# Mixture of experts over sorted rows: 31 blocks of 128 rows in place of all experts over all rows

### What does this kernel compute?

```python
scores = jax.nn.sigmoid(x @ router_w.T)                      # 512 x 16
_, topk_idx = jax.lax.top_k(scores + e_bias[None, :], 4)
topk_w = jnp.take_along_axis(scores, topk_idx, axis=1)
topk_w = topk_w / (topk_w.sum(axis=-1, keepdims=True) + 1e-20)
combine = jnp.zeros((T, E), x.dtype).at[jnp.arange(T)[:, None], topk_idx].add(topk_w)
def step(acc, xs):
    gu_w, d_w, c = xs                                        # 768 x 1024, 1024 x 384
    g, u = jnp.split(x @ gu_w.T, 2, axis=1)
    y = jax.nn.silu(g) * u @ d_w.T
    return (acc + c[:, None] * y, None)
routed, _ = jax.lax.scan(step, jnp.zeros_like(x), (gate_up_proj, down_proj, combine.T))
shared = jax.nn.silu(x @ shared_gate_w.T) * (x @ shared_up_w.T) @ shared_down_w.T
return x + routed + shared
```

### What does the change do?

Each token's four choices are given places in an array of rows sorted by expert, every expert's rows padded to a multiple of 128; this takes at most 31 blocks. The rows are written there by 16 indirect DMAs (512 KB each), a table in SBUF tells the expert of each block, and SyncE loads the weights of every block by that table (four pieces of 768 KB for gate and up, three of 512 KB for down). The shared expert runs first, as four rounds of 128 tokens each. In a round the 128 rows are the stationary side, with 48 matmuls of 384 columns for gate and up and 18 of 512 for down; the rows and the products are turned by TensorE transposes. Each block's output is stored to DRAM, and 16 indirect DMAs gather it at the end, where VectorE weighs and adds it. The padded array is cleared during cross attention by 31 stores of 512 KB. `r["places"]` is a chain of some 15 small VectorE operations, `split_gu` and `split_dn` split one piece, `rows_high` and `rows_low` split half a block of turned rows.

```diff
+                    if STEPS <= g < STEPS + BLOCKS:
+                        sp.dma_start(keep["xs_dram"][(g - STEPS) * P:(g - STEPS + 1) * P, :], zero[:]).then_inc(cleared, 16)
...
+BLOCKS = TOK * TOP // P + E * (P - 1) // P
+LOADS = BLOCKS + 1
+ROUNDS = TM + BLOCKS
...
+        def load_of(i):
+            return max(0, i - TM + 1)
...
-                with sp.Fori(1, N) as e:
-                    for i in range(IK):
-                        sp.wait_ge(lo_gu[i], e)
-                        load_gu(e, i)
-                    sp.wait_ge(lo_dn, e)
-                    load_dn(e)
+                def load_gu(q, e):
+                    src = io["gate_up"][bass.ds(e, 1), :, q * GK:(q + 1) * GK, :].rearrange("o p k n -> p (o k n)")
+                    return sp.dma_start(gu_raw[q], src)
+                def load_dn(j, e):
+                    src = io["down"][bass.ds(e, 1), :, j, :].rearrange("o p n -> p (o n)")
+                    return sp.dma_start(dn_raw[j], src)
+                r["load"](sp)
+                for q in range(2):
+                    sp.sem_inc(in_gu[q], 16)
+                for q in range(2, GP):
+                    load_gu(q, E).then_inc(in_gu[q], 16)
+                for j in range(IK):
+                    load_dn(j, E).then_inc(in_dn[j], 16)
+                sp.wait_ge(r["table_ready"], 1)
+                with sp.Fori(0, BLOCKS) as b:
+                    which = sp.value_load(r["expert"][0:1, bass.ds(b, 1)], min_val=0, max_val=E - 1)
+                    for q in range(GP):
+                        sp.wait_ge(lo_gu[q], b + 1)
+                        load_gu(q, which).then_inc(in_gu[q], 16)
+                    for j in range(IK):
+                        sp.wait_ge(lo_dn[j], b + 1)
+                        load_dn(j, which).then_inc(in_dn[j], 16)
...
+                def load_x(b):
+                    if b >= 2:
+                        pool.wait_ge(x_turned, 2 * (b - 1))
+                    nc.gpsimd.dma_start(x_in[b % 2], keep["xs_dram"][b * P:(b + 1) * P, :]).then_inc(in_x[b % 2], 16)
+                def store_y(b):
+                    pool.wait_ge(y_copied, 2 * b + 2)
+                    nc.gpsimd.dma_start(keep["ys_dram"][b * P:(b + 1) * P, :], y_out[b % 2]).then_inc(y_stored[b % 2], 16)
+                r["constants"](pool)
+                pool.wait_ge(r["place_ready"], 1)
+                for n in range(TOP * TM):
+                    nc.gpsimd.indirect_dma_start(keep["xs_dram"], bass.IndirectOffsetOnAxis(ap=r["place"][:, n:n + 1], axis=0),
+                                                 xn[:, n % TM, :], None).then_inc(scattered, 16)
+                pool.wait_ge(scattered, 16 * TOP * TM)
+                AHEAD = 5
+                for b in range(AHEAD):
+                    load_x(b)
+                for b in range(BLOCKS):
+                    store_y(b)
+                    if b + AHEAD < BLOCKS:
+                        load_x(b + AHEAD)
+                for b in range(2):
+                    pool.wait_ge(y_stored[b], 16 * ((BLOCKS + 1 - b) // 2))
+                for m in range(TM):
+                    for j in range(TOP):
+                        n = TOP * m + j
+                        if n >= len(gathered):
+                            pool.wait_ge(x_done, n - len(gathered) + 1)
+                        nc.gpsimd.indirect_dma_start(gathered[n % len(gathered)], None, keep["ys_dram"],
+                                                     bass.IndirectOffsetOnAxis(ap=r["place"][:, j * TM + m:j * TM + m + 1], axis=0)).then_inc(in_y[m], 16)
...
+                def copy_y(b):
+                    act.wait_ge(y_banked, TM + b + 1)
+                    if b >= 2:
+                        act.wait_ge(y_stored[b % 2], 16 * (b // 2))
+                    for h in range(2):
+                        nc.scalar.activation(y_out[b % 2][:, h * 512:(h + 1) * 512], y[h][:], ACT.Copy).then_inc(y_copied, 1)
...
+                for i in range(ROUNDS + 2):
+                    if i - 2 >= TM:
+                        copy_y(i - 2 - TM)
+                    if TM <= i - 1 < ROUNDS:
+                        for j in range(IK):
+                            split_dn(load_of(i - 1), j)
+                    more = TM <= i + 1 < ROUNDS
+                    if more:
+                        split_gu(load_of(i + 1), 0)
+                        split_gu(load_of(i + 1), 1)
+                        rows_high(i + 1 - TM, 0)
+                    if 0 <= i - 1 < ROUNDS:
+                        act.wait_ge(h_turned, i)
+                        nc.scalar.activation(ht_hi[:, :, :].rearrange("p k n -> p (k n)"), h_bank[:], ACT.Copy).then_inc(ht_hi_ready, 1)
+                    if more:
+                        split_gu(load_of(i + 1), 2)
+                        split_gu(load_of(i + 1), 3)
+                        rows_high(i + 1 - TM, 1)
+                    if i < ROUNDS:
+                        if i < TM - 1:
+                            act.wait_ge(gu_banked, i + 1)
+                        else:
+                            act.wait_ge(used_gu[GP - 1], load_of(i) + 1)
+                        if i >= 1:
+                            act.wait_ge(h_ready, i)
+                        nc.scalar.activation(silu[:], gate[i % 2][:], ACT.Silu).then_inc(silu_ready, 1)
...
+                for i in range(ROUNDS + 2):
+                    if 0 <= i - 2 < TM:
+                        add_shared(i - 2)
+                    if TM <= i - 1 < ROUNDS:
+                        for j in range(IK):
+                            split_dn(load_of(i - 1), j)
+                    if i == 2:
+                        r["places"](dve)
+                    more = TM <= i + 1 < ROUNDS
+                    if more:
+                        split_gu(load_of(i + 1), 0)
+                        split_gu(load_of(i + 1), 1)
+                        rows_low(i + 1 - TM, 0)
+                    if 0 <= i - 1 < ROUNDS:
+                        dve.wait_ge(ht_hi_ready, i)
+                        nc.vector.tensor_tensor(ht_lo[:, :, :].rearrange("p k n -> p (k n)"), h_bank[:], ht_hi[:, :, :].rearrange("p k n -> p (k n)").bitcast(F32),
+                                                ALU.subtract).then_inc(ht_lo_ready, 1)
+                    if more:
+                        split_gu(load_of(i + 1), 2)
+                        split_gu(load_of(i + 1), 3)
+                        rows_low(i + 1 - TM, 1)
+                    if i < ROUNDS:
+                        dve.wait_ge(silu_ready, i + 1)
+                        if i >= 1:
+                            dve.wait_ge(h_turned, i)
+                        nc.vector.tensor_tensor(h_f[:], up[i % 2][:], silu[:], ALU.mult).then_inc(h_ready, 1)
+                    if i == 1:
+                        r["weigh"](dve)
+                for m in range(TM):
+                    dve.wait_ge(in_y[m], 16 * TOP)
+                    for j in range(TOP):
+                        n = TOP * m + j
+                        if n >= 1:
+                            dve.wait_ge(x_done, n)
+                        else:
+                            dve.wait_ge(y_shared, 2 * TM)
+                        nc.vector.scalar_tensor_tensor(out=x[:, m, :], in0=gathered[n % len(gathered)], scalar=r["weight"][:, j * TM + m:j * TM + m + 1],
+                                                       in1=x[:, m, :], op0=ALU.mult, op1=ALU.add).then_inc(x_done, 1)
...
+                def gate_up(i, half):
+                    b, l = i - TM, load_of(i)
+                    for q in (2 * half, 2 * half + 1):
+                        pe.wait_ge(lo_gu[q], l + 1)
+                        if b >= 0 and q % 2 == 0:
+                            pe.wait_ge(x_lo, 2 * b + half + 1)
+                        if q == 0 and i >= 2:
+                            pe.wait_ge(h_ready, i - 1)
+                        for k in range(q * GK, (q + 1) * GK):
+                            hi = bx_hi[:, k * P:(k + 1) * P] if b >= 0 else keep["xt_hi"][:, k, i * P:(i + 1) * P]
+                            lo = bx_lo[:, k * P:(k + 1) * P] if b >= 0 else keep["xt_lo"][:, k, i * P:(i + 1) * P]
+                            for a, (rows, w) in enumerate([(hi, gu_hi), (hi, gu_lo), (lo, gu_hi)]):
+                                for s, bank in enumerate((gate[i % 2], up[i % 2])):
+                                    last = nc.tensor.matmul(bank[:], rows, w[:, k, s, :], start=(k == 0 and a == 0), stop=(k == DK - 1 and a == 2), skip_group_check=True)
+                        if i >= TM - 1:
+                            last.then_inc(used_gu[q], 1)
+                        elif q == GP - 1:
+                            last.then_inc(gu_banked, 1)
...
+                def down(i):
+                    l = load_of(i)
+                    pe.wait_ge(ht_lo_ready, i + 1)
+                    if 1 <= i <= TM:
+                        pe.wait_ge(y_shared, 2 * i)
+                    if i > TM:
+                        pe.wait_ge(y_copied, 2 * (i - TM))
```

(224 more changed lines are left out.)

160 lines of the change are left out of this document (61 added, 99 removed).

### What did one profiled run look like?

The page is one execution under the profiler, slowest core; times in us unless marked ns, Lnnn a source line. Parts: engine busy times, 40 slices in busy tenths (PEclk is TensorE's granted clock), DMA queues, the critical chain, the costliest instruction groups (busy, mean ns, idle before and its releaser), DMA issues. The chain is left out here.

```text
span 3119.7 us, 36125 instructions
## 1 busy us (share of the span) xinstructions
PE 2917.1 (94%) x14314; PEld 1982.4 (64%) x14314; DVE 1526.2 (49%) x1534; ACT 1332.3 (43%) x1968; POOL 200.3 (6%) x70
## 2 busy tenths in 40 slices
PE   6479999999997999999999996977799999999999
PEld 4357777777774444444444445755578888888887
DVE  4553323323323676777677675357444343444433
ACT  2231222222223877877877871256222222222221
POOL 0201221221212000000000000000000000000000
PEclk9779999999998999999999998989899999999999
DMA  3134445454445333333333321352132223222220
GB/s 142 63 128 149 149 155 159 153 161 151 153 149 199 119 122 116 121 119 118 115 121 123 113 85 61 122 150 53 65 132 87 94 87 108 94 89 96 98 81 27
DMA packets 162524, 360.62 MB, mean 116 GB/s; under 512 B 16592, under 2 KB 83792, under 8 KB 151120
## 3 DMA queue, kind: packets, MB, share of 16 engines
q1 hardware_dynamic: 161488, 358.38, 35.2%
q10 hardware_dynamic: 912, 0.53, 0.1%
HBM read 245.62 MB, written 113.25 MB: 115 GB/s over the span
## 5 line engine op out<-in xcount | busy, mean ns | idle before, releaser
L894 ACT ACTIVATE a_e<-a_score,guard,rstd_all 128x512 f32<-128x512 f32 x1024 | 713.4, 777 | 199.7 <-PE a_score L979 199.7
L993 PE MATMUL a_acc<-a_e,a_v_in 128*64 128x512 f32 x2048 | 495.3, 604 | 0.0
L979 PE MATMUL a_score<-a_q,a_k_in 64*128 64x512 f32 x3072 | 427.3, 410 | 16.2 <-DMA a_k_in<-k_scratch 16.2
L979 PEld LDWEIGHTS a_score<-a_q,a_k_in 64*128 64x128 f32 x3072 | 270.4, 185 | 270.3 <-ACT a_e L894 206.1
L914 DVE TENSOR_TENSOR x_now<-x_now,a_e 128x2048 f32<-128x2048 f32 x120 | 274.6, 2290 | 122.6 <-ACT a_e L894 122.5
L914 DVE TENSOR_TENSOR a_e_more<-a_e_more,a_e 128x2048 f32<-128x2048 f32 x120 | 274.4, 2289 | 115.0 <-ACT a_e L894 114.9
L633 ACT ACTIVATE sums<-c_kp,bias_k 128x512 fp32r<-128x512 f32 x128 | 88.1, 688 | 532.3 <-PE c_kp L765 532.3
L689 DVE SCALAR_TENSOR_TENSOR sums<-c_kp,bias_k,sums 128x512 fp32r<-128x512 f32 x128 | 96.1, 751 | 407.4 <-ACT x_now L636 407.4
L993 PEld LDWEIGHTS a_acc<-a_e,a_v_in 128*64 128x64 f32 x2048 | 124.9, 136 | 239.6 <-issue 167.4
L765 PE MATMUL c_kp<-c_c_hi,c_wk_hi 128*128 128x512 f32 x512 | 203.9, 398 | 15.3 <-DVE c_c_lo L682 12.3
L609 POOL TENSOR_TENSOR rstd_all<-c_var,c_power 128x64 f32<-128x64 f32 x16 | 168.8, 10549 | 616.5 <-DVE c_var L712 616.5
(11 more groups left out here) (290 smaller groups left out, 4549.3 us busy)
## 6 DMA issues: line engine op xcount, KB each, us to landing
k_scratch<-sums SPq DMA_DIRECT2D x128, 512.0 KB, 2.7
a_k_in<-k_scratch SPq DMA_DIRECT2D x128, 512.0 KB, 3.3
sums<-in_gate_up_dram SPq DMA_DIRECT2D x34, 1024.0 KB, 4.8
vc_scratch<-w_raw_next SPq DMA_DIRECT2D x64, 512.0 KB, 4.2
a_v_in<-vc_scratch SPq DMA_DIRECT2D x128, 256.0 KB, 2.6
w_raw_next<-in_down_dram SPq DMA_DIRECT2D x17, 1536.0 KB, 6.3
q_t<-in_gate_up_dram SPq DMA_DIRECT2D x17, 1024.0 KB, 4.9
c_raw<-in_ctx_t_dram SPq DMA_DIRECT2D x16, 1024.0 KB, 7.7
```

The costliest lines, as they stand in the source:

```text
L894: nc.scalar.activation(e[:, b, j, i, :], score[j][t % BANKS][:], ACT.Exp, bias=keep["guard"][:, 2 * p + j, masked:masked + 1], scale=keep[ ...
L979: last = nc.tensor.matmul(score[j][t % BANKS][:], k_in[rows, b, kh, i * P:(i + 1) * P], q[rows, p % 2, part, :], start=(a == 0), stop=(a = ...
L993: last = nc.tensor.matmul(acc[p % 2][rows, :], v_in[:, b, i, rows], e[:, g % 2, j, i, :], start=(chunk == 0 and i == 0), stop=(chunk == ST ...
```

### What were the times without the change?

| what | value |
| --- | --- |
| time, median of 3 (lowest to highest) | 3121.81 us (3120.01 to 3122.19) |
| profiled execution: its time, its span | 3121.4 us, 3119.7 us |
| granted TensorE clock, mean | 0.965 |
| busy TensorE / VectorE / ScalarE | 94% / 49% / 43% of the span |
| expert stage, first gate matmul to end of span | 2266.5 to 3119.7 us |
| DMA over the span | 360.6 MB, 116 GB/s mean |
| issue to landing, a 1,024 KB piece of gate and up (median) | 4.8 us |
| issue to landing, a 1,536 KB piece of down (median) | 6.3 us |

### What did the forecast say?

The prediction took one chain of loads, splits and down matmuls to bound each block round: 23 us, 25.5 with allowances. Start 2355, 31 rounds 790 and 50 behind them gave 3195 us, range 3100 to 3290.

### Did it help?

New time over old: 1.0309, so slower.

The changed kernel takes 3217.55 us (median of 4 runs, 3215.32 to 3219.64) against 3121.07 us before: a ratio of 1.0309, 95% interval 1.0296 to 1.0322, or 96 us more. The profiled execution spans 3217.9 us, and all of the loss but some 1.6 us lies in the expert stage: the 24 matmuls of the first of the earlier trace rows end at 2265.6 us here and at 2264.0 before, so that clearing the array during cross attention cost next to nothing.

A forecast was written before the change was run, and what follows sets the result against it.

The forecast's parts named there:

- this wait: Block rounds: SyncE's gate and up loads queue behind down loads that wait for VectorE's split of an earlier block's down weights.
- The cut in TensorE's work: Expert stage: TensorE's work falls to about 14 us a round, from 48 narrower matmuls, 18 of 512 columns and transposes.
- The chain of a round: Block rounds: one chain from down split through loads, splits, matmuls and output copy closes each round, 23 us.
- The loads: Within each round: the down buffer's reload and two gate-and-up pieces land in an estimated 8.4 us.
- The down matmuls: Within each round, after the splits and low parts: 4.1 us.
- the allowance: On each block round: clock, semaphores and contention raise 23 us to 25.5 us.
- The clock: Block rounds: TensorE idles some 9 us; after an idle stretch 24 matmuls took 8.39 us instead of about 5.5.
- The sum: Whole kernel: blocks start near 2355 us, 31 rounds take 790, the work behind them 50; 3195 us.
- The tail: Behind the block rounds: last down, store, 8 MB gather and output, 50 us.
- The other side: Block rounds: loads hide, VectorE's 13 us and TensorE's 14 set 15.5 us a round, ending at 2885; faster had chance 0.20.
- 13 us a round for the weights: Block rounds: DMA at about 350 GB/s needs 13 us for 4.7 MB of weights, 16 with rows in and out.

### Why was the prediction right?

**The main cause.** The changed kernel is 96 us slower (3217.6 us against 3121.1) because of the order in which SyncE issues the loads. A block's gate and up loads stand behind the down loads of the block before it, and those wait for VectorE to split the down weights of the block before that; ScalarE and VectorE need the gate and up pieces right after that split. So every round shows the whole path of a load, 10.0 us from the last down split to the second piece in SBUF, and with it a round takes 26.9 us in the middle. The forecast named this wait and the way it comes about. In those ten microseconds the DMA engines are nearly full, at a share of 0.97, because all of a round's weights are asked for at once; in the rest of the round they move little (0.60 over the whole of it). With the gate and up loads issued ahead of those down loads, and nothing else changed, a round takes 14.4 us and the kernel 2852.8 us: 8.6% faster than before instead of 3.1% slower. The cut in TensorE's work was real; the order of one queue took more than all of it back.

**Two parts of that cause.** Runs that leave out the reloads of weights in the block rounds take it apart. In the order of the change the kernel took 3217.6 us with reloads and 2943.9 without; with gate and up issued first it took 2852.8 and 2841.2. So with the old order the transfers cost 274 us, with the better one 12, and even with no transfer the old order costs 103 us. Of those, about 84 (2.7 us in each of 31 rounds) are ScalarE's wait until VectorE has done the last down split and SyncE has passed it on; the rest falls in rounds in which TensorE's clock dropped: without reloads most rounds take 17.1 us at a granted clock of 1.00, the others 18 to 20 us (0.91 in two that were read), with down matmuls of 5.1 to 6.4 us instead of 4.1. The prediction had the first part and said nothing of the second.

**The chain of a round** was forecast as the last down split, the loads until two pieces of gate and up have landed, the splits of a piece, the low parts, the down matmuls, the output copy and the next down splits, 23 us before any allowance. The trace of the changed kernel shows these links in that order (only the transposes of the rows, 1.1 us, stand where the low part of the products, 0.6, was put). Two were sized too small. The loads were to land in 8.4 us and took 10.0: SyncE spent 2.1 us on the last down load's issue, the read of the table and the waits before the second piece was issued, and 7.86 us went until it landed. The down matmuls were put at 4.1 us, with their slowing left to the allowance, and took 4.9 to 6.5 in the middle rounds.

**The clock.** The prediction expected TensorE to idle some 9 us a round and to come out of it slower. It idled 10.5 us, and the first down matmuls after it came every 0.43 us (7 in 2.99 us), the lower of the clock's two levels, 1.2 GHz (the granted clock there is 0.50): at 2.4 GHz 512 columns took 0.229 (18 matmuls in 4.13 us). The allowance of 2.5 us a round for clock, semaphores and contention was about 1.4 us short over a middle round. With matmuls added that fill the hole and compute nothing, the clock is 0.99 and the kernel takes 3170.3 us: 47 us of the 96 come back, the filler's own cost included. The lowered clock is a consequence of the exposed load and not a cause beside it: with the better order the clock is 1.00 in the rounds without any filler. The Trainium skill, page TensorE: Matmul & The Clock Gate, section What's actually happening, says that the throttled state is the default and that activity releases it; the trace agrees, with 0.76 granted over the rounds as they were and 0.99 with the hole filled.

**The sum.** Forecast: blocks from 2355 us, 31 rounds of 25.5 us (790), 50 us behind them, 3195 in all. Measured: 2355.3, 31 rounds of 25.9 us (802.9), 59.7, in all 3217.9. That the mean round came within 0.4 us is in part luck: the middle rounds were 1.4 us longer than forecast (26.9), and the first and the last (13.7 and 13.2 us, in which no load is awaited) with the second (23.2) took 31 us of that back, which the forecast had not set apart. The tail was 10 us longer than forecast. Of its 59.7 us the gather took 29.8: 20.5 until GpSimd had come to the last of its 16 transfers and 9.3 until that one landed.

**The other side.** The forecast gave as the strongest way to a faster kernel, with a chance of 0.20, that the loads hide and VectorE and TensorE set a round of 15.5 us, ending at 2885. It was priced about right, and it is what the order of the loads alone decides: 14.4 us and 2852.8.

**What was wrong in the argument, without harm to the sum.** DMA was said to need 13 us a round for the weights and 16 with the rows, at 350 GB/s when full. In the better order a round of 14.4 us moves all of it, at 400 GB/s. The 350 came from dividing a mean rate by a mean share, 94 GB/s by 0.27, in a stage whose DMA engines were mostly idle; the quotient is 364 in the block rounds of the changed kernel (211 by 0.58) and 396 in the better order, so it is no measure of a full rate. Why it varies was not tried.

### What carries over to other kernels?

In a queue that issues in order, a load waits for every wait in front of it: list the loads in the order in which their buffers come free and are needed again, not in the order of the loop that names them. To see whether a load is late for its size or for its place, set the share of the DMA engines during the wait beside their share over the whole round. Here it was 0.97 in the 10 us of waiting and 0.60 over the round of 27 us: the wait alone looks like a lack of bandwidth, the round says that there was time to move the same bytes earlier, and the run with another order, 14.4 us a round, shows it. And a run with the transfers taken out isn't the floor that a better order can reach, if the order also ties engines to each other.

### What did the runs show of the hardware that was not expected?

- One core moved 400 GB/s over 200 us, loads of 768 and 512 KB with the rows' loads and stores among them, at a DMA share of 1.01, and no engine waited for a load in that stretch; the median landing of a down load only rose from 4.7 to 5.8 us (over the whole execution) and that of a gate and up piece fell. What grew were the transfers of rows, from 3.5 to 7.4 us for a load and from 2.9 to 6.2 for a store, at no engine's cost. The Trainium skill, page Perfetto Trace Analysis, section Roofline, has 358 GB/s as a core's share of the memory and says that a core alone can pull more, up to about 120% of it; 400 is 112%, and the trace agrees.
- An indirect DMA of 128 rows of 4 KB occupied GpSimd for 0.95 to 1.0 us in most cases and the next began 0.3 us later; GpSimd was busy with 16 of them for some 21.5 us, at the scatter and again at the gather.
